# Last dense layer's residual bias on VectorE, diagonals and first variances of the last edge stage on ScalarE

### What does this kernel compute?

```python
loops = jnp.arange(n, dtype=edge_index.dtype)
ei = jnp.concatenate([edge_index, jnp.stack([loops, loops])], axis=1)
src, dst = (ei[0], ei[1])
for l in range(W.shape[0]):
    h = x @ W[l]
    a_src = h @ att_src[l]
    a_dst = h @ att_dst[l]
    logit = jax.nn.leaky_relu(a_src[src] + a_dst[dst], NEG_SLOPE)
    m = jax.ops.segment_max(logit, dst, num_segments=n)
    e = jnp.exp(logit - m[dst])
    s = jax.ops.segment_sum(e, dst, num_segments=n)
    alpha = e / s[dst]
    msg = h[src] * alpha[:, None]
    x_att = jax.ops.segment_sum(msg, dst, num_segments=n) + bias[l]
    y = x + x_att
    mu = jnp.mean(y, axis=-1, keepdims=True)
    var = jnp.var(y, axis=-1, keepdims=True)
    x = (y - mu) * jax.lax.rsqrt(var + LN_EPS) * gamma[l] + beta[l]
...
x = _layernorm(x + _L3_gnn_ref(x, edge_index, L3_gnn_W, ...), axis=-1)
```

### What does the change do?

The bias of layer 4's residual (`dense_resb`) is added by DVE in one operation and no longer by POOL in two. In b4 ACT makes the diagonals (`b4_diagonal`, a copy scaled by alpha) and, with a running sum over squares (`b4_squares`, `b4_root`), the first variances; POOL's diagonals and DVE's first moments go from that stage. The order of the steps within a tick, and how many ticks a step lags, are set anew on all engines in a3, a4 and b4, and the dense layer is spread over 55 steps instead of 58. In the diff the lists of a4 are left out where they are those of a3.

```diff
--- before.py
+++ after.py
@@ -347,7 +347,7 @@
                         "pre": opened("soft_pre", 1), "exp": opened("soft_exp", 1), "done": opened("soft_done", 1)}
 
         TE = {"a0": EG + 6, "b0": EG + 8, "e1": EG + 7, "e2": EG + 5, "a3": EG + 5, "b3": EG + 3, "a4": EG + 5, "b4": EG + 5}
-        D4_TICKS = 58
+        D4_TICKS = 55
         plan = []
         for ph in ("a0", "soft0", "b0", "e1", "e2", "a3", "soft3", "b3", "a4", "soft4", "b4"):
             n = TE.get(ph, 1)
@@ -585,20 +585,20 @@
                     e2_ld(tau)
                     e2_st(tau - 5)
                 elif ph == "a3":
-                    d_st(4, d - 9)
-                    d_res(4, d - 5)
+                    d_st(4, d - 6)
+                    d_res(4, d - 1)
+                    d_ld(4, d)
                     a3_ld(tau)
-                    d_ld(4, d)
-                    a3_st(tau - 5)
+                    a3_st(tau - 4)
                 elif ph == "b3":
                     b3_ld(tau)
                     b3_st(tau - 3)
                 elif ph == "a4":
...
                 elif ph == "b4":
                     b4_ld(tau)
                     b4_ld2(tau)
@@ -642,15 +642,6 @@
                         last = gp.tensor_tensor(du[j % 5][:, 4 * h:4 * h + 4, :], du[j % 5][:, 4 * h:4 * h + 4, :],
                                                 wide(R_BIN, 4), ALU.add)
                     last.then_inc(s["npre"].sem, 1)
-
-            def dense_resb(j):
-                s, i, k = d_of(j)
-                if k == 4:
-                    pool.wait_ge(*s["res"].at(i))
-                    for h in range(2):
-                        last = gp.tensor_tensor(dres[i % 4][:, 4 * h:4 * h + 4, :],
-                                                dres[i % 4][:, 4 * h:4 * h + 4, :], wide(R_BET1, 4), ALU.add)
-                    last.then_inc(s["resb"].sem, 1)
 
             def a0_src(t):
                 s, T = E["a0"], tiles["a0"]
...
@@ -769,16 +760,13 @@
                     e2_g(tau)
                     e2_rs(tau - 4)
                 elif ph == "a3":
-                    a3_g(tau - 2)
-                    d_resb(4, d - 5)
+                    a3_g(tau - 1)
                 elif ph == "b3":
                     b3_diag(tau)
                 elif ph == "a4":
...
                 elif ph == "b4":
                     b4_st(tau - 5)
-                    b4_diag(tau)
                     b4_resb(tau)
 
         @block.tensor
@@ -1220,26 +1208,26 @@
                     e2_gp0(tau - 2)
                 elif ph == "a3":
                     a3_dots(tau - 4)
-                    a3_T(tau - 3)
-                    d_Pa(4, d - 3)
-                    d_Pb(4, d - 3)
+                    d_T(4, d)
+                    d_Pa(4, d - 1)
+                    d_Pb(4, d - 1)
+                    a3_T(tau - 1)
                     a3_Tx(tau - 2)
-                    d_T(4, d - 2)
                 elif ph == "b3":
                     b3_y0(tau - 1)
                     b3_accp(tau)
                     b3_y(tau - 1)
                 elif ph == "a4":
...
                 elif ph == "b4":
-                    b4_accp(tau)
-                    b4_y0(tau)
-                    b4_y(tau)
+                    b4_y(tau - 2)
+                    b4_accp(tau - 1)
+                    b4_y0(tau - 1)
 
         @block.scalar
         def _(act):
@@ -1483,6 +1471,33 @@
                     last = sc.activation(T["f"][t % 4][:, c, :], y[:, c * P:(c + 1) * P], ACT.Copy,
                                          scale=esm[t % 8][:, 5, c:c + 1])
                 last.then_inc(s["out"].sem, 1)
+
+            def b4_diagonal(t):
+                s, T = E["b4"], tiles["b3"]
+                if t == 0:
+                    act.wait_ge(*SOFT["soft4"]["done"].at(0))
+                if t >= 2:
+                    act.wait_ge(*s["accp"].at(t - 2))
+                for c in range(ET):
+                    col = t * ET + c
+                    last = sc.activation(T["diag"][t % 2][:, c, :], ident[:, :], ACT.Copy, scale=alpha[:, col, 1:2])
+                last.then_inc(s["diag"].sem, 1)
+
+            def b4_squares(t):
+                s, T, y = E["b4"], tiles["b3"], banks[5 + 2 * (t % 2)]
+                act.wait_ge(*s["y"].at(t))
+                if t >= 4:
+                    act.wait_ge(*s["st"].at(t - 4))
+                for c in range(ET):
+                    last = sc.activation(T["f"][t % 4][:, c, :], y[:, c * P:(c + 1) * P], ACT.Square,
+                                         accum_out=esm[t % 8][:, 4, c:c + 1])
+                last.then_inc(s["mom"].sem, 1)
+
+            def b4_root(t):
+                s, sm = E["b4"], esm[t % 8]
+                act.wait_ge(*s["mom"].at(t))
+                linked(sc.activation(sm[:, 3, :], sm[:, 4, :], ACT.Ln, scale=1.0 / P, bias=scal[:, K_EPS:K_EPS + 1]))
+                sc.activation(sm[:, 5, :], sm[:, 3, :], ACT.Exp, scale=-0.5).then_inc(s["rs"].sem, 1)
 
             def soft(ph):
                 s, T = SOFT[ph], tiles["soft0" if ph == "soft0" else "soft3"]
...
@@ -1565,26 +1580,28 @@
                     e2_th1(tau - 3)
                     e2_Cx(tau - 1)
                 elif ph == "a3":
+                    d_out(4, d - 5)
+                    d_rs2(4, d - 3)
+                    a3_C(tau - 2)
                     a3_Cx(tau - 3)
-                    d_rs2(4, d - 6)
-                    d_rs(4, d - 4)
-                    a3_C(tau - 3)
-                    d_C(4, d - 3)
-                    d_out(4, d - 7)
+                    d_rs(4, d - 1)
+                    d_C(4, d)
                 elif ph == "b3":
                     b3_out(tau - 3)
                     b3_rs(tau - 2)
                 elif ph == "a4":
...
                 elif ph == "b4":
-                    b4_rs(tau - 1)
-                    b4_out(tau - 3)
-                    b4_rs2(tau - 2)
+                    b4_diag(tau - 1)
+                    b4_out(tau - 5)
+                    b4_sq(tau - 2)
+                    b4_rs(tau - 2)
+                    b4_rs2(tau - 3)
 
         @block.vector
         def _(dve):
@@ -1810,6 +1827,12 @@
                     dve.wait_ge(*s["resb"].at(i))
                     ve.tensor_tensor(flat(u), flat(u), flat(dres[i % 4]), ALU.add).then_inc(s["sum"].sem, 1)
 
+            def dense_resb(j):
+                s, i, k = d_of(j)
+                if k == 4:
+                    dve.wait_ge(*s["res"].at(i))
+                    ve.tensor_tensor(dres[i % 4], dres[i % 4], wide(R_BET1, G), ALU.add).then_inc(s["resb"].sem, 1)
+
             def dense_prelu(j):
                 s, i, k = d_of(j)
                 if k == 0:
...
@@ -2036,8 +2059,6 @@
                 s, T = E["b4"], tiles["b3"]
                 f, y = T["f"][t % 4], banks[5 + 2 * (t % 2)]
                 dve.wait_ge(*s["rs"].at(t))
-                if t >= 4:
-                    dve.wait_ge(*s["st"].at(t - 4))
                 for c in range(ET):
                     last = ve.scalar_tensor_tensor(f[:, c, :], y[:, c * P:(c + 1) * P], esm[t % 8][:, 5, c:c + 1],
                                                    rows[:, R_GAM1, :], ALU.mult, ALU.mult)
...
@@ -2223,35 +2245,36 @@
                     e2_S(tau)
                     d_mom(3, d - 2)
                 elif ph == "a3":
-                    d_sh(4, d - 6)
-                    d_mom(4, d - 4)
-                    d_xa(4, d - 5)
-                    a3_tab(tau - 4)
-                    d_t(4, d - 4)
-                    d_mom2(4, d - 5)
-                    d_ua(4, d - 3)
-                    d_ub(4, d - 3)
+                    a3_tab(tau - 5)
+                    d_t(4, d - 2)
+                    d_sh(4, d - 4)
+                    d_mom2(4, d - 3)
+                    d_ua(4, d - 1)
+                    d_ub(4, d - 1)
+                    d_resb(4, d - 2)
+                    d_mom(4, d - 1)
+                    d_xa(4, d - 2)
                 elif ph == "b3":
                     b3_S(tau)
                     b3_acc(tau - 1)
                     b3_mom(tau - 2)
                 elif ph == "a4":
...
                 elif ph == "b4":
                     b4_S(tau)
-                    b4_mom(tau - 1)
-                    b4_mom2(tau - 2)
-                    b4_t(tau - 1)
-                    b4_sh2(tau - 2)
-                    b4_u(tau - 1)
-                    b4_acc(tau)
+                    b4_mom2(tau - 3)
+                    b4_t(tau - 2)
+                    b4_sh2(tau - 4)
+                    b4_acc(tau - 1)
+                    b4_u(tau - 2)
 
 
 _ORDER = ('x', 'tab_i', 'tab_f', 'pcol', 'drow', 'weight', 'cmp', 'type', 'rowflag', 'w', 'c', 'r', 'b', 'embed')
```

More of the change, by code:

```diff
@@ L596, in _ @@
                 elif ph == "a4":
-                    d_st(4, d - 9)
-                    d_res(4, d - 5)
+                    d_st(4, d - 6)
+                    d_res(4, d - 1)
+                    d_ld(4, d)
                     a4_ld(tau)
-                    d_ld(4, d)
-                    a4_st(tau - 5)
```

(67 more changed lines are left out.)

### What does the profiler show before the change?

One profiled execution on the slowest core, in us unless ns is written; L12 is line 12 of the kernel. 1 busy time (PEld: TensorE's weight loads), 2 busy tenths in 40 slices (PEclk: granted clock), 3 DMA queues, 4 the chain that ended last, 5 costly groups with the idle time before them and its releaser, 6 DMA issues.

```text
span 4718.9 us, 70414 instructions
## 1 busy us (share of the span) xinstructions
PE 3680.8 (78%) x20659; PEld 3064.5 (65%) x20954; DVE 3483.8 (74%) x12544; ACT 2277.9 (48%) x5788; POOL 2768.6 (59%) x2655
## 2 busy tenths in 40 slices
PE   4788885667667489898799999977758867767775
PEld 4788884667667466665577777757756657765554
DVE  5788888888888688988455555536666666649997
ACT  1555554365565578787344444434532235532222
POOL 4555551766666477777333333347734447748887
PEclk8777776887888799999788888977769987758887
DMA  2555553545555355554333333447746657755553
GB/s 86 175 167 166 167 166 113 161 155 161 156 158 164 117 177 190 193 190 155 119 123 126 126 126 126 126 147 255 272 155 199 203 196 270 264 173 163 162 166 118
DMA packets 357045, 781.99 MB, mean 166 GB/s; under 512 B 65026, under 2 KB 70479, under 8 KB 356540
## 3 DMA queue, kind: packets, MB, share of 16 engines
q1 hardware_dynamic: 300217, 688.55, 43.4%
q0 software_dynamic: 56448, 88.92, 6.8%
HBM read 493.54 MB, written 288.00 MB: 166 GB/s over the span
## 4 chain that ended last, share of the span: by engine, by line
PE 50%; DVE 29%; issue 9%; DMA 5%; ACT 5%; SPq 1%; POOL 1%; DVEq 0%; POOLq 0%; ACTq 0%
PE psum L811 22%; PE psum L1035 6%; PE psum L895 4%; PE psum L830 3%; DMA x<-b_f 3%; PE psum L808 3%; DVE dst L1699 2%; PE psum L868 2%; DVE du L1797 2%; PE psum L966 2%; PE psum L1024 2%; PE psum L1023 2%; DVE du L1785 2%; DVE est6b L1699 1%; DVE dw L1791 1%
## 5 line engine op out<-in xcount | busy, mean ns | idle before, releaser
L1262 ACT ACTIVATE du<-du,dsm 128x128 f32<-128x128 f32 x1568 | 623.4, 483 | 8.6 <-DVE dsm L1837 7.5
L635 POOL TENSOR_TENSOR dsm<-dsm,neg_half 128x8 f32<-128x8 f32 x147 | 244.2, 1661 | 464.9 <-DVE dsm L1708 464.9
L808 PE MATMUL psum<-split,ones_bf 128*128 128x512 bf16 (+2 forms) x1077 | 409.7, 380 | 123.5 <-DVE du L1775 60.9
L626 POOL DMA_INDIRECT e_xs<-x,src x392 | 405.7, 1035 | 144.2 <-issue 116.9
L626 POOL DMA_INDIRECT a_xs<-x,src x392 | 388.7, 992 | 130.8 <-issue 103.2
L811 PE MATMUL psum<-w,dT 128*128 128x128 f32 (+1 forms) x1568 | 428.6, 387 | 2.5
L727 POOL TENSOR_SCALAR b_diag<-ident,alpha 128x128 f32<-128x128 f32 x392 | 247.2, 648 | 277.2 <-PE psum L811 189.7
L808 PEld LDWEIGHTS psum<-split,ones_bf 128*128 128x128 bf16 x1372 | 159.8, 116 | 356.2 <-issue 181.7
L811 PE MATMUL psum<-m,dT 128*128 128x128 f32 x1568 | 284.8, 342 | 126.8 <-DVE du L1797 124.0
L1699 DVE BATCH_NORM_STATS2 dst<-psum 128x6 f32<-128x128 f32 x1176 | 255.8, 282 | 159.6 <-PE psum L811 141.1
L1035 PE MATMUL psum<-b_S,b_xs 128*128 128x256 f32 (+3 forms) x784 | 293.0, 526 | 98.2 <-issue 76.5
(11 more groups left out here) (318 smaller groups left out, 10521.8 us busy)
## 6 DMA issues: line engine op xcount, KB each, us to landing
x<-du SPq DMA_DIRECT2D x196, 512.0 KB, 2.9
dx<-x SPq DMA_DIRECT2D x196, 512.0 KB, 4.8
xdt_store<-a_xdT SPq DMA_DIRECT2D x147, 256.0 KB, 4.7
b_drow<-in_drow SPq DMA_DIRECT2D x147, 256.0 KB
b_xdT<-xdt_store SPq DMA_DIRECT2D x147, 256.0 KB
dx<-in_x SPq DMA_DIRECT2D x49, 512.0 KB, 4.1
x<-b_f SPq DMA_DIRECT2D x98, 256.0 KB, 3.9
e_xd<-x SPq DMA_DIRECT2D x98, 256.0 KB
```

The costliest lines, as they stand in the source:

```text
L626: gp.indirect_dma_start(out=to, out_offset=None, in_=frm, in_offset=bass.IndirectOffsetOnAxis(ap=index[:, c:c + 1], axis=0)).then_inc(s_se ...
L635: gp.tensor_tensor(sm[:, 5, :], sm[:, 4, :], neg_half[:, :], ALU.pow).then_inc(s["rs"].sem, 1)
L808: te.matmul(bank[:, 0:c1 - c0], ones_bf[:, :], split[:, which, c0:c1], start=True, stop=True)
L1262: last = sc.activation(to[:, g, :], frm[:, g, :], ACT.Identity, scale=sm[:, rs, g:g + 1], bias=sm[:, sh, g:g + 1])
```

### How fast was the old version?

| | before |
|---|---|
| time, median of 3 runs | 4719.03 us (4715.45 to 4722.82) |
| profiled execution, its own time | 4720.69 us |
| span of the trace | 4718.9 us |
| PE busy | 3680.8 us (78%) |
| DVE busy | 3483.8 us (74%) |
| POOL busy | 2768.6 us (59%) |
| ACT busy | 2277.9 us (48%) |
| mean granted TensorE clock | 0.829 |

### What happened to the run time?

Run time went up by 1.8%.

The changed kernel takes 4805.91 us (median of 4 runs, 4798.94 to 4816.93), the kernel before 4720.85 us beside it: ratio 1.0184, 95% interval 1.016 to 1.0208, slower by 85 us. The profiled execution took 4798.94 us, its span is 4797.2 us.

A forecast was written before the change was run, and what follows sets the result against it. It took VectorE as the limit in b4 and, with no engine full, the 13.96 us product-to-product loop in a3 and a4; savings of 65 + 85 = 150 us gave 4570 us, range 4490 to 4650.

The forecast's parts named there:

- 1.46 us a group off VectorE: In b4: the first moments and short operations behind them leave VectorE, 72 us over 49 groups.
- 65 us for the sake of a new loop: In b4: gain counted at 65 us, not 72, since squares and root now stand in a loop from product to scaling.
- ACT's price of one operation: In b4: four scaled copies and four squares at 0.478 us each add 3.8 us a group to ACT's about 2.2.
- the new order takes these out of the loop: In a3 and a4: edge steps ahead of the 2.08 us scaling leave the product-to-product loop; 85 us less over 48 items.
- The gain of 1.8 us an item: In a3 and a4: perhaps 1.8 us won of each item's 13.96 us, 85 us over 48 items.
- the 10.9 us of the transfers: In a3 and a4: the DMA's own work per item, 0.78 of 13.96 us.
- named as a danger: In a3 and a4: the residual addition on VectorE lengthens each loop by over 1 us; slower overall had chance 0.04.
- a time of 4780 us: Strongest slower case: the addition lengthens a3/a4 loops and ACT's eight operations make b4's loop exceed VectorE's 9.3 us.
- 10.5 us of TensorE per item: In a3 and a4: TensorE's own work per item, 0.75 of 13.96 us.

### Why was the prediction wrong?

**The main cause.** The kernel became slower by 85 us (4720.85 to 4805.91) because the new order of steps in the two stages of gathers, a3 and a4, closed a longer ring of waits than the one it opened. TensorE opens each tick (one step of the fixed order) with the dots of an edge group, the dots wait for VectorE's copy of the dots before, and that copy was moved to the start of VectorE's next tick, which comes after the dense item's statistics, residual addition, moments and sum (its tail). So all of TensorE's work for an item (1024 nodes of the dense layer, and two edge groups beside it) and VectorE's tail came one after the other, 17.1 us an item; the ring before took 13.96 us and had only 7.9 us of TensorE in it. Moving only that copy ahead of the tail, with everything else as in the change, gave 4691.25 us; ACT's copies of the edge group then closed the next ring, behind a root that waits for the same tail. With them moved ahead too the kernel took 4605.38 us, a ratio of 0.9759 (0.9737 to 0.9781) to before.

**The last edge stage: right.** The prediction took 1.46 us a group off VectorE, which was the full engine there, 72 us in all, and counted 65 us for the sake of a new loop. With that half of the change alone the kernel took 4657.56 us, 63 us less; in the changed kernel a group takes 7.84 us for 9.17. That the number fits so well is in part luck: VectorE's work fell by more than was counted, some 1.8 us a group, and some 0.5 us of it came back as idleness, so VectorE no longer sets the pace there alone. ACT's price of one operation was about right (0.386 us a diagonal and 0.277 + 0.207 us a square with its sum, where 0.478 us had been taken for each), but the operations overlap, and ACT's work grew by 2.6 us a group where 3.8 had been counted.

**The stage of gathers and the dense layer: the step that failed.** The prediction saw that the product waits behind edge steps of other engines and said that "the new order takes these out of the loop", for 85 us. The order took those out and put others in, and instead of 85 us less the way from the first gather to the last edge stage took 146 us more. The gain of 1.8 us an item behind those 85 us was a guess between the loop's 13.96 us and the 10.9 us of the transfers: the length of the new loop was not added up. The prediction compared how busy the engines are (none was full) and how long the dense loop is, but did not walk the new order queue by queue: what stands first in TensorE's tick, whom it waits for, and what stands ahead of that in that engine's queue. That walk needs no new run; both closing waits can be found in the diff. With both rings opened this part took 46 us less than before the change, so the saving was there, but only about half of the 85 us. The kernel's 4605.38 us then lie within the range of 4490 to 4650.

**The residual addition: named as a danger, harmless.** The prediction feared over 1 us a loop from it, and with a slower last stage a time of 4780 us. The measured 4805.91 us are near that figure by chance: the last stage gained, and the addition was not the cause. With the addition alone put back on GpSimd the kernel took 4798.62 us, which can't be told from 4805.91 (ratios to before 1.0165, 1.0146 to 1.0184, and 1.0184, 1.016 to 1.0208). With the rings opened it took 4604.31 us with the addition on GpSimd and 4605.38 us with it on VectorE.

**TensorE's price per item: taken as fixed.** The sum used 10.5 us of TensorE per item. In the changed kernel the same work takes 12.9 us by the mean of 240 us (10.8 us before): the granted clock is at its lower level for 10.2 us of an item instead of 6.8, and the wait lies in the fast stretch, which has 3.39 us of work in 6.50 us. By this estimate that is some 2.1 of the 3.1 us lost per item. It came with the ring and went with it, to 11.2 us an item with both copies early. Filling the wait did not buy it off: with 22 transposes there the item still took 17.1 us and the slow stretch 10.2. What sets the length of the slow stretch stays open.

### What carries over to other kernels?

When steps of two pipelines share in-order queues, a short step (here a copy of 0.17 us) that another engine waits for belongs ahead of the long tail of the other pipeline; placed behind it, it ties both pipelines into one ring. After a reordering, follow every engine's first instruction of a tick to its releaser, and that releaser's queue back, and look whether the way returns to where it began. Busy shares can't show this: in 3200 to 3440 us, within the first stage of gathers, every engine of the changed kernel is less busy than before (TensorE 181.66 for 185.28 us, GpSimd 116.06 for 181.37), while the stage gets longer. And once a ring is opened, look for the next one behind it: here the first move gave 115 us and the second 86 more.

### What did the runs show of the hardware?

In this kernel a gain on VectorE was swallowed while TensorE's clock fell: with the residual addition (1.12 us) moved from VectorE's tail to GpSimd an item kept its 17.1 us or so, and TensorE's work moved to the lower clock (busy 195.13 for 181.66 us of 240, mean clock 0.66 for 0.70, with 1027 matmuls for 1025). Three kernels with different waits, the changed one, the one with the addition on GpSimd and the one with 22 transposes in the wait, had the same mean length of an item, 17.1 to 17.2 us. That the clock is the reason is not shown.

The Trainium skill ("TensorE: Matmul & The Clock Gate", section "HAM oscillation — how this bites in real kernels") describes loops in which TensorE waits in every round and starts the next at the half clock. The trace of the kernel before agrees: in three items from 3326 us on the clock falls in the wait for the scaling, 0.3 to 0.8 us after TensorE's last matmul, and the next products start at 0.50. In the changed kernel it goes between 0.50 and 1.00 in every item too, but falls only after the wait, behind some 1.7 us of dots at the full clock. A microsecond of each, before and then after:

```profile
3327.00:3328.00 1.00, 0.00 (x0) 0.00 (x0) 1.00 (x6) 1.00 (x3) 0.91 (x1) 0.83 1.04 402
```

```profile
3318.00:3319.00 1.00, 1.00 (x9) 0.97 (x8) 0.00 (x0) 0.00 (x0) 0.00 (x0) 0.88 0.39 121
```

With the wait filled by transposes the clock fell at the same place, in the dots, with no idle time of TensorE above 0.8 us in the item.
